# Binary 3x3 convolution over stacked signs: five matmul passes instead of six, with a second tile of shifted signs

## The edit

The tile `xd` holds the same signs shifted up by two rows, on the image's own partitions, and shifted by two rows and one column on the other 64. Four more transfers a chunk fill it. The third filter row then takes two passes: its first two taps in one matmul over `xd`, and its last tap in one over `xs`. The weights' tile is laid out for this by ten small copies instead of six.

```diff
-PASSES = 6
+PASSES = 5
+WIDE = W + 2
...
         xs = sb("xs", [128, 2, 2, H + 2, W + 2], BF16)
+        xd = sb("xd", [128, 2, 2, H * (W + 2)], BF16)
...
-                wait(sp, shifted[b], 32 * nth)
+                wait(sp, shifted[b], 96 * nth)
                 passed(sp)
+                first, last = max(ROWS * k - 1, 0), (H if k == NCH - 1 else ROWS * (k + 1) - 1)
+                n = (last - first) * WIDE
                 for i in range(2):
                     rows, other = slice(i * C, (i + 1) * C), slice((1 - i) * C, (2 - i) * C)
+                    signs = xs[rows, p.r, i, :, :].rearrange("p r c -> p (r c)")
                     sp.dma_start(xs[other, p.r, i, ROWS * k:ROWS * (k + 1), :],
                                  xs[rows, p.r, i, ROWS * k + 1:ROWS * (k + 1) + 1, :]).then_inc(shifted[b], 16)
+                    sp.dma_start(xd[rows, p.r, i, first * WIDE:first * WIDE + n],
+                                 signs[:, (first + 2) * WIDE:(first + 2) * WIDE + n]).then_inc(shifted[b], 16)
+                    sp.dma_start(xd[other, p.r, i, first * WIDE:first * WIDE + n - 1],
+                                 signs[:, (first + 2) * WIDE + 1:(first + 2) * WIDE + n]).then_inc(shifted[b], 16)
...
-                    pe.wait_ge(taps_ready, 6)
+                    pe.wait_ge(taps_ready, 10)
...
-                    pe.wait_ge(shifted[(p.r + kk) % 2], 32 * (7 * p.h + (7 * p.r + kk) // 2 + 1))
+                    pe.wait_ge(shifted[(p.r + kk) % 2], 96 * (7 * p.h + (7 * p.r + kk) // 2 + 1))
...
                 for t in range(PASSES):
-                    dy, dx = 2 * (t // 3), t % 3
                     for i in range(2):
+                        if t < 3:
+                            taps = xs[:, p.r, i, ROWS * k:ROWS * (k + 1), t:t + W]
+                        elif t == 3:
+                            taps = xd[:, p.r, i, :].rearrange("p (r c) -> p r c", c=WIDE)[:, ROWS * k:ROWS * (k + 1), 0:W]
+                        else:
+                            taps = xs[:, p.r, i, ROWS * k + 2:ROWS * k + 2 + ROWS, 2:2 + W]
                         mm = pe.matmul(y_b[i * C:(i + 1) * C, :CH].rearrange("p (r c) -> p r c", c=W), cw_pass[:, i, t, :],
-                                       xs[:, p.r, i, ROWS * k + dy:ROWS * k + dy + ROWS, dx:dx + W],
-                                       start=(t == 0), stop=(t == PASSES - 1))
+                                       taps, start=(t == 0), stop=(t == PASSES - 1))
...
-                    for dst, first in ((cw_pass[rows, d, 0:3, :], 0), (cw_pass[rows, d, 3:6, :], 6),
-                                       (cw_pass[rows, 1 - d, 0:3, :], 3)):
-                        nc.vector.tensor_copy(dst, taps[:, first:first + 3, :]).then_inc(taps_ready, 1)
+                    for dst, src in ((cw_pass[rows, d, 0:3, :], taps[:, 0:3, :]),
+                                     (cw_pass[rows, 1 - d, 0:3, :], taps[:, 3:6, :]),
+                                     (cw_pass[rows, d, 3, :], taps[:, 6, :]),
+                                     (cw_pass[rows, 1 - d, 3, :], taps[:, 7, :]),
+                                     (cw_pass[rows, d, 4, :], taps[:, 8, :])):
+                        nc.vector.tensor_copy(dst, src).then_inc(taps_ready, 1)
```

## What the kernel has to compute

```python
xb = jnp.sign(xn)                                    # xn: after the norms
Wb = jnp.sign(W)                                     # (64, 64, 3, 3)
y = _conv(xb, Wb, PAD) + b[None, :, None, None]      # padding 1
beta_map = _conv(mean_over_channels(abs(xn)), box, PAD)
x = x + relu(y * beta_map * alpha[None, :, None, None])
...
for e in range(E):                                   # tokens = layer norm of x
    h = gelu(tokens @ w1[e] + b1[e])
    out = out + combine[:, e:e + 1] * (h @ w2[e] + b2[e])
```

## The kernel as it stood

| | |
|---|---|
| median of 3 runs | 1754.85 us |
| the profiled execution, its own time | 1753.31 us |
| its span in the profile | 1751.5 us |
| TensorE matmul busy | 1664.3 us, 95% |
| TensorE weight load busy (overlaps matmuls) | 639.5 us, 37% |
| VectorE busy | 1352.7 us, 77% |
| ScalarE busy | 1229.2 us, 70% |
| GpSimd busy | 692.3 us, 40% |
| chain of waits that ended last: TensorE | 77% of the span |
| of it, the convolution's matmuls (L646) | 7% of the span |
| mean granted TensorE clock | 0.975 of full speed |
| transfers | 80803 packets, 146.23 MB |

### Its profile

One profiled execution on the slowest core, in us unless ns is written; L12 is line 12 of the kernel. 1 busy time (PEld: TensorE's weight loads), 2 busy tenths in 40 slices (PEclk: granted clock), 3 DMA queues, 4 the chain that ended last, 5 costly groups with the idle time before them and its releaser, 6 DMA issues.

```text
span 1751.5 us, 43959 instructions
## 1 busy us (share of the span) xinstructions
PE 1664.3 (95%) x10257; PEld 639.5 (37%) x10257; DVE 1352.7 (77%) x4982; ACT 1229.2 (70%) x2223; POOL 692.3 (40%) x2180
## 2 busy tenths in 40 slices
PE   6999958799999999999999999999999999999998
PEld 2333313233333333333333333333333333333332
DVE  3888842788888887887878887888788888888886
ACT  5666648777777777777767777777677777656554
POOL 2444402644444443444434434444344444444310
PEclk8999957899999999999999999999999999999999
DMA  5888634221212122121212121212121211110000
GB/s 168 260 257 253 221 130 133 82 76 51 79 50 72 59 64 65 47 75 57 71 58 73 60 73 59 70 62 70 59 73 60 73 60 51 36 43 17 22 22 27
DMA packets 80803, 146.23 MB, mean 83 GB/s; under 512 B 14224, under 2 KB 72064, under 8 KB 80544
## 3 DMA queue, kind: packets, MB, share of 16 engines
q1 hardware_dynamic: 79520, 142.52, 25.6%
q10 hardware_dynamic: 1024, 0.85, 0.2%
HBM read 78.64 MB, written 51.38 MB: 74 GB/s over the span
## 4 chain that ended last, share of the span: by engine, by line
PE 77%; issue 9%; POOL 5%; DVE 5%; ACT 2%; SPq 1%; POOLq 1%; DVEq 0%; DMA 0%; ACTq 0%
PE bank L716 23%; PE bank L741 20%; PE bank L646 7%; PE bank L488 6%; PE bank L683 5%; PE bank L727 4%; PE bank L503 4%; PE bank L495 4%; PE bank L738 2%; POOL rtz L1343 1%; POOL rtz L1344 1%; PE bank L702 1%; POOL rtz L1342 1%; POOL prt L1345 1%; ACT hid L905 1%
## 5 line engine op out<-in xcount | busy, mean ns | idle before, releaser
L1180 DVE TENSOR_TENSOR hs<-bank,hid 128x448 f32<-128x448 f32 x896 | 553.8, 619 | 226.5 <-ACT hid L905 225.5
L905 ACT ACTIVATE hid<-bank,b1s 128x448 f32<-128x448 f32 x896 | 520.2, 632 | 220.6 <-PE bank L716 218.1
L716 PE MATMUL bank<-u,w1s 64*128 64x448 f32 x1792 | 459.5, 588 | 8.8 <-issue 5.1
L741 PE MATMUL bank<-hs,w2s 128*64 128x448 f32 x1792 | 426.6, 552 | 0.8 <-DVE hs L1180 0.8
L1342 POOL TENSOR_TENSOR rtz<-rt 112x8 f32<-112x8 f32 x336 | 67.8, 202 | 427.8 <-DVE rt L1161 409.8
L716 PEld LDWEIGHTS bank<-u,w1s 64*128 64x128 f32 x1792 | 135.5, 184 | 223.0 <-ACT hid L905 160.6
L1398 POOL TENSOR_TENSOR x1t<-x1t,u 128x448 f32<-128x448 f32 x112 | 138.0, 1232 | 175.6 <-DVE u L1170 175.6
L846 ACT ACTIVATE xs<-vt,par 64x448 bf16<-64x448 f32 x224 | 170.2, 760 | 15.8 <-DVE par L1085 14.3
L741 PEld LDWEIGHTS bank<-hs,w2s 128*64 128x64 f32 x1792 | 112.3, 136 | 154.4 <-issue 126.4
L727 PE MATMUL bank<-ct,spread 64*128 64x448 bf16 x896 | 160.0, 350 | 5.6 <-DVE hs L1180 4.6
L861 ACT ACTIVATE yr<-bank,par 128x448 f32<-128x448 f32 x112 | 81.2, 725 | 113.6 <-PE bank L646 113.6
(11 more groups left out here) (130 smaller groups left out, 2543.5 us busy)
## 6 DMA issues: line engine op xcount, KB each, us to landing
v_scratch<-x1t SPq DMA_DIRECT2D x112, 224.0 KB, 2.9
out_dram<-ob SPq DMA_DIRECT2D x112, 224.0 KB, 2.0
vt<-v_scratch SPq DMA_DIRECT2D x16, 896.0 KB, 4.8
xin<-in_x_dram SPq DMA_DIRECT2D x16, 896.0 KB, 4.8
xs<-xs SPq DMA_DIRECT2D x224, 58.0 KB, 2.0
xin<-in_x_dram SPq DMA_DIRECT2D x56, 224.0 KB, 3.6
xs<-in_x_dram SPq DMA_DIRECT2D x56, 224.0 KB, 3.5
vt<-v_scratch SPq DMA_DIRECT2D x16, 672.0 KB, 4.1
```

Source lines behind the costliest of these rows:

```text
L716: pe.matmul(z_b[i][:, :CH], w1s[rows, m * 128:(m + 1) * 128], u[rows, k, :], start=True, stop=True).then_inc(z_ps, 1)
L741: mm = pe.matmul(rows[i], w2s[:, m, :], hs[:, 2 * (m % 2) + i, :], start=False, stop=(m == EP - 1))
L905: nc.scalar.activation(hid[:, 2 * (m % 2) + i, :], z_b[i][:, :CH], ACT.Gelu, bias=b1s[:, m:m + 1]).then_inc(h_done, 1)
L1180: nc.vector.tensor_tensor(hs[:, h, :], cb_b[i][:, :CH], hid[:, h, :], ALU.mult).then_inc(s_done, 1)
```

## Timing with the edit

About level: a run takes 0.34% more time than it did.

| | before | after |
|---|---|---|
| median, us | 1754.05 (1752.24 to 1755.15, 7 runs) | 1760.19 (1757.16 to 1763.36, 7 runs) |
| ratio after / before | | 1.0034, 95% interval 1.0018 to 1.0051 |
| profiled execution, us | 1753.31 | 1758.0 |
| its span, us | 1751.5 | 1756.1 |
| TensorE matmul busy, us | 1664.3 | 1648.6 |

The change made the kernel slower by a third of a per cent, where 1735 us had been forecast, 20 us less than the 1754.85 us then known. The pass is gone, and still the time rose. This is the convolution in the timeline of TensorE after the change (start us, us, what, count); it answers to the earlier trace rows.

The account below looks back on a forecast made before the run. The prediction took TensorE to bound the steady stretch: 102 x 0.208 = 21.2 us saved, less 1 to 2 us likeliest, giving 1735 us, between 1730.5 and 1743 us, with chance 0.90 of faster by over 0.2%.

Parts of the forecast that it names:

- The change removes one pass, 0.208 us a step.: TensorE's convolution: twelve matmuls take 1.25 us, 0.208 us for one pass of two; one pass goes from each of 112 chunks.
- TensorE bounds the steady stretch, so 102 steps save 21.2 us.: Steady stretch: TensorE busy 97.06 of 100 us, VectorE 79.76; 102 convolutions save 21.2 us, ten in the fill count nothing.
- the first layer behind the convolution: TensorE after the convolution: needs the previous part's activations; its weight loads already wait on them, 0.7 us at the longest.
- A little comes back, 1 to 2 us.: Taken off the saving in the likeliest case, for the first layer behind the convolution waiting on activations.
- The added transfers stay off the path, since their landing has twelve steps of slack.: Four transfers a chunk, 58 KB landing in 1.9 us; signs taken twelve steps ahead, so several times that stays off the path.
- The stated way to the other side: Slow odd transfer, filling stretch or queue hold-up makes TensorE wait 0.25 us a step or more: about 1762 us; slower, chance 0.05.
- the row with the landing time: Profile row on the existing transfers: 58 KB each, landing in 1.9 us; the prediction took the added ones to be alike.

## Afterwards

### Why the prediction was wrong

The main cause of the measured outcome: the four extra issues a chunk overload SyncE's queue while the pipeline fills and delay the whole steady part by 10.9 us, and of the 21.2 us counted for the shorter convolution only some 6 us arrive (12.2 us gained in the steps, 5.9 us lost at the jumps of the loop). The sum is a loss, of 4.6 us in the profiled executions and of 6.1 us by the medians. In what follows, the fill is the time until the first expert matmul, and a step is the work between one chunk's first expert matmul and the next one's. 70 of the 112 steps run in a loop of 14 steps, with four jumps back; the others are unrolled. Eight of the loop's steps lie at a jump, 62 away from one. Point by point:

- **"The change removes one pass, 0.208 us a step."** Right. The convolution took 1.05 us in place of 1.25 us, and the unrolled steps with a convolution became 0.19 us shorter each.
- **"TensorE bounds the steady stretch, so 102 steps save 21.2 us."** Wrong, and the dearest step. With the five passes alone and no second tile at all the kernel took 1746.96 us, 6.5 us less than before, not 21. A busy share of 97% was read as one limit; in the loop VectorE stood just behind it, and at times ahead of it already before. VectorE's last product of a step frees the banks into which TensorE spreads the next step's routing weights, and it came late once TensorE ran 0.2 us ahead: the starts of that spreading matmul and of the expert matmuls ahead of it lie 62.3 us apart in all over the 62 steps, 56.4 us before. Cutting two of VectorE's products in half took 13.1 us off the five-pass kernel and 7.5 us off the six-pass one, and with that cut in both the 62 loop steps away from the jumps differed by the full 0.20 us each (12.4 us in all); without it by 5.8 us. The prediction looked for the coming wait at the first layer behind the convolution, for ScalarE's activations; it came at the first spreading matmul of the next step, for VectorE.
- **"A little comes back, 1 to 2 us."** Mis-sized. VectorE kept some 6 us, and the four jumps back of the loop took 5.9 us more (118.2 against 112.3 us), an item that the prediction did not have. The jumps took 116.6 to 119.6 us in every five-pass kernel without padding, with extra transfers or without, and 111.7 to 112.9 us in the six-pass ones. Ninety-six idle instructions put ahead of TensorE's program brought them to 111.5 us and the kernel without the second tile from 1746.96 to 1742.86 us. TensorE stood idle there for 12.2 us after the change and 5.1 us before. Ahead of each jump's first matmul two packets of instructions were fetched after the change, and one before it or with the padding; that TensorE's longer idle time is the wait for the second is an inference. Behind each of the longer idle times the granted clock fell to half (1.2 GHz); before the change, and with the padding, it stayed full there.
- **"The added transfers stay off the path, since their landing has twelve steps of slack."** Wrong. The landing did keep its median of 2.0 us, and TensorE waited for it once, for 1.2 us, in the fill. But each of these issues also took the queue 0.6 us, and six a chunk (3.8 us) are more than the 3.2 us in which ScalarE makes a chunk's signs in the fill. The loads of the signs' input stand behind them in the same queue and came late; ScalarE waited 10.6 us for them. The four transfers added to six passes cost 10.7 us, with the first expert matmul 11.9 us late and nothing lost behind it. Cut to 0.9 KB each they cost as much (1758.48 us with five passes, against 1746.96 us without them), while the same bytes in two issues a chunk in place of four cost nothing (1742.63 us).
- **The stated way to the other side** named this queue and the filling stretch, with 0.25 us a step or more over the steady stretch. The queue and the fill were right. But no steady step waited for a transfer: with the transfers alone, beside six passes, the part behind the fill took 1413.96 us, before 1414.03 us. That the measured 1760.19 us is near the 1762 us named is chance, for it is made up of other parts. Its chance of 0.05 was too small, because the row with the landing time was taken for the cost of a transfer and the issue time was not read at all.

The sum of the parts, from the profiled executions: the fill +10.9, the unrolled part -6.0, the jumps +5.9, the loop's other steps -6.2, together +4.6 us, where the medians say +6.1.

The Trainium skill, DMA: Bandwidth & Descriptors, section "Issuing engines are not separate DMA queues", says that the time which a sequencer takes to start a transfer is usually small beside the transfer. Here the measured 0.6 us an issue was small against a landing of 2.0 us and still decided the fill, as six of them came in a row. The Trainium skill, Runtime: NRT & Kernel Launch, section "Instruction fetch mechanics", says that instructions stream in blocks of 16 KiB, 256 instructions each, and that a taken branch out of the fetched window stops the engine until its target has come. The traces agree as far as they reach: the packets of the queue that moved at the jumps are 16 KB (91 packets, 1.49 MB), one turn of the loop has 2592 instructions of TensorE before the change and 2536 after, and TensorE stood idle at each jump, by 1.1 to 1.7 us with one packet and by 2.6 to 3.4 us with two, over all the kernels run.

What stays open: why two packets stand at the jump for one place of the code and one for the other, when the whole run has 91 of them either way. Padding was tried with one length only, so the runs show that the place matters, not which place is good. That the five-pass loop would be free of loss with padding, the cut on VectorE and two issues all together was not run.

### What to carry to other kernels

Shortening the busiest engine's work by x in a step pays x only if the next engine has x of slack at the very instruction that frees the shared buffer. Measure the distance between the starts of the two groups around that place over all steps, for a table of waits can show only a part of it, and try a cut of the second engine's work to see what it holds. Count transfers on one queue by their issue times as well as by bytes and landings, against the shortest chunk time of any stretch, the fill included, and ask which loads stand behind them. When a loop's body changes length, read the gaps at its jumps before believing a small difference.

### What the runs showed of the hardware

- The added transfers inside the on-chip memory held SyncE's queue for about 0.6 us each, whether they carried 0.9 KB from one partition, 58 KB from 64 or 116 KB over 128 partitions (most often 0.58 to 0.60 us), with 0.64 us from issue to issue.
- 26.6 MB of further transfers inside the on-chip memory, 18% more than before, left the steady steps as they were (the 62 loop steps took 790.2 us with them and 790.9 us without).
- The eight steps at the four jumps of one loop took 6.7 us more or less by the place of TensorE's instructions alone (118.2 against 111.5 us): its idle time at each jump was 2.6 to 2.9 us for the five passes alone, and 1.1 to 1.4 us with 96 idle instructions ahead.
- TensorE's clock went with its idle time at the jumps: behind each of the four idle times of 2.9 to 3.3 us in the changed kernel the granted clock fell from 2.4 to 1.2 GHz; behind those of 1.1 to 1.4 us in the kernel before it did not. At the lower clock the second layer and the convolution took 3.5 us from 706.02 us on, against 1.9 us from 1003.53 us on at the full clock.
